# Latent attention in 64x64 score tiles over two banks, and the ternary rows turned in mid-step

**Profiler page.** One profiled execution on the slowest core, in us unless ns is written; L12 is line 12 of the kernel. 1 busy time (PEld: TensorE's weight loads), 2 busy tenths in 40 slices (PEclk: granted clock), 3 DMA queues, 4 the chain that ended last, 5 costly groups with the idle time before them and its releaser, 6 DMA issues.

```text
span 402.7 us, 8366 instructions; the slowest of 8 cores (395.3 to 402.7 us)
## 1 busy us (share of the span) xinstructions
PE 321.2 (80%) x2735; PEld 223.3 (55%) x2735; DVE 275.6 (68%) x690; ACT 258.7 (64%) x676; POOL 200.9 (50%) x233
## 2 busy tenths in 40 slices
PE   0779988613999999157699999999999999988752
PEld 0447556401577776024366667676676767665621
DVE  2278756786497787235576867888888986866564
ACT  0468767415466665025989897979989797986232
POOL 4468865214433330257575757757566574621230
PEclk9999988555799999656999999999999999999885
DMA  4622313481122220000000000000000000000000
GB/s 128 199 61 91 98 50 99 119 251 31 44 52 53 55 44 28 26 13 14 2 15 1 15 0 10 6 3 14 2 15 7 2 9 2 7 2 3 7 7 22
DMA packets 12224, 16.16 MB, mean 40 GB/s; under 512 B 1955, under 2 KB 9254, under 8 KB 12182
## 3 DMA queue, kind: packets, MB, share of 16 engines
q1 hardware_dynamic: 9718, 12.53, 10.5%
q0 software_dynamic: 1248, 2.56, 2.8%
q10 hardware_dynamic: 1216, 0.53, 0.5%
HBM read 13.05 MB, written 2.56 MB: 39 GB/s over the span
## 4 chain that ended last, share of the span: by engine, by line
PE 48%; ACT 18%; issue 12%; DVE 10%; POOL 8%; DMA 4%; ACTq 0%; POOLq 0%; DVEq 0%
POOL perceiver_rnorm L1062 5%; PE bank L1284 4%; ACT probs L1100 4%; PE bank L843 4%; PE bank L844 4%; PE bank L845 4%; PE bank L1321 4%; ACT perceiver_q_diag L1085 3%; PE bank L871 2%; PE bank L1242 2%; ACT perceiver_squares L1111 2%; PE bank L1222 2%; DMA ctx_rows<-ctx 2%; PE bank L1210 2%; PE bank L598 2%
## 5 line engine op out<-in xcount | busy, mean ns | idle before, releaser
L1062 POOL TENSOR_TENSOR perceiver_rnorm<-perceiver_square_sums,half_pow 128x8 f32<-128x8 f32 x48 | 83.0, 1737 | 42.7 <-DVE perceiver_square_sums L1205 42.3
L1205 DVE TENSOR_REDUCE perceiver_square_sums<-perceiver_squares 128x8 f32<-128x512 f32 x48 | 31.5, 681 | 32.8 <-ACT perceiver_squares L1111 32.8
L1100 ACT ACTIVATE probs<-bank,perceiver_neg_peak 128x128 f32<-128x128 f32 x128 | 45.5, 372 | 0.4
L823 POOL DMA_INDIRECT experts_rows_blk<-z_out,row_of x23 | 22.2, 965 | 38.2 <-PE bank L853 26.3
L1321 PE MATMUL bank<-perceiver_kT,perceiver_q_diag 128*128 128x128 f32 x256 | 35.4, 281 | 4.0 <-ACT probs L1100 3.3
L1184 DVE SCALAR_TENSOR_TENSOR perceiver_qk_n<-perceiver_rnorm,bank 128x512 f32<-128x512 f32 x48 | 31.8, 680 | 8.8 <-POOL perceiver_rnorm L1062 8.8
L1111 ACT ACTIVATE perceiver_squares<-bank 128x512 f32<-128x512 f32 x48 | 27.7, 619 | 14.2 <-PE bank L1212 14.2
L1321 PEld LDWEIGHTS bank<-perceiver_kT,perceiver_q_diag 128*128 128x128 f32 x256 | 31.1, 191 | 7.2 <-issue 6.3
L1210 PE MATMUL bank<-w_h,perceiver_z_h 128*128 128x512 bf16 x80 | 31.7, 396 | 2.2 <-POOL perceiver_z_l L1056 2.2
L1211 PE MATMUL bank<-w_l,perceiver_z_h 128*128 128x512 bf16 x80 | 31.6, 395 | 0.0
L1212 PE MATMUL bank<-w_h,perceiver_z_l 128*128 128x512 bf16 x80 | 31.6, 395 | 0.0
(11 more groups left out here) (250 smaller groups left out, 886.6 us busy)
## 6 DMA issues: line engine op xcount, KB each, us to landing
attention_raw<-split_w SPq DMA_DIRECT2D x16, 480.0 KB, 3.5
sorted_y<-experts_rows_blk SPq DMA_DIRECT2D x23, 64.0 KB, 1.5
ternary_raw<-tern_w SPq DMA_DIRECT2D x1, 768.0 KB, 6.5
z_out<-z_rows SPq DMA_DIRECT2D x8, 64.0 KB, 3.2
perceiver_w_out<-perc_out SPq DMA_DIRECT2D x1, 512.0 KB
out<-xres SPq DMA_DIRECT2D x8, 64.0 KB, 1.5
experts_rows_blk<-z_out,row_of POOLq DMA_INDIRECT x23, 2.9
ctx_rows<-ctx ACTq DMA_DIRECT2D x1, 320.0 KB, 8.4
```

The lines of the kernel that those rows point to most:

```text
L1062: pool.tensor_tensor(rnorm[:, b], square_sums[:, b], c.half_pow[:, 0:8], ALU.pow).then_inc(rnorm_done, 1)
L1100: act.activation(probs[:, b, u], ps_s[:, u * P:(u + 1) * P], ACT.Exp, bias=neg_peak[:, b, u:u + 1], accum_out=sums[:, b, u:u + 1]).then_in ...
L1205: dve.reduce_sum(square_sums[:, b], squares[:, b].rearrange("p (h d) -> p h d", d=D1), AX.X).then_inc(reduced, 1)
```

**Starting point.**

| | before |
|---|---|
| time, median of 3 runs | 404.0 us (402.44 to 418.91) |
| profiled execution | 404.54 us |
| span of its slowest core | 402.7 us (395.3 to 402.7 over the cores) |
| TensorE busy (matmul) | 321.2 us, 80% |
| VectorE busy | 275.6 us, 68% |
| ScalarE busy | 258.7 us, 64% |
| GpSimd busy | 200.9 us, 50% |
| chain that ended last | TensorE 48%, ScalarE 18%, issue 12%, VectorE 10%, GpSimd 8%, DMA 4% |

**Task.**

```python
# x: [B=128, S=64, D=128], ctx_1024 the same shape, mask [B, S]
x = x + tanh(g_xattn[0]) * causal_attention(layernorm(x), ctx, ctx)       # 16 heads of 8
x = x + tanh(g_ffn[0])   * mixture_of_experts(layernorm(x))               # 8 experts, 2 chosen
x = x + tanh(g_xattn[1]) * perceiver(ctx, layernorm(x), mask)
x = x + tanh(g_ffn[1])   * ternary_ffn(x)

def perceiver(x, latents, mask):                 # 16 heads of 64, INNER = 1024
    xn, ln = layernorm(x, g, b), layernorm(latents, g, b)
    q = ln @ Wq
    k, v = split(concatenate([xn @ Wkv, ln @ Wkv], axis=1))   # 64 + 64 keys
    qn, kn = rmsnorm(q, qn_g) * 64 ** -0.5, rmsnorm(k, kn_g)  # for each head
    sim = where(mask of the 64 context keys and ones, qn @ kn.T, -max)
    return (softmax(sim) @ v) @ Wout + bout

def bitlinear(x, w):                             # ternary_ffn: silu(gate) * up, then down
    return act_quant(x) @ weight_quant(w).T      # 8 bits for x, -1, 0, 1 for w
```

**Modification.**

- A unit g is now one quarter of the heads (4) and both sequences of the tile. Keys and v are made in two products of 256 columns, one for each sequence, in place of one of 512.
- `q_diag` and its memset go; q is copied once, 128x512, in place of twice 64x512. A score product is 64x64 stationary by 128 columns: two heads (r, upper and lower half of the contraction rows) by two sequences (q, lower and upper half of the output rows), eight of them in a unit. The two r write to two different banks.
- The mask is added ahead of the scores by four products of 128 columns, in place of one of 256 behind them.
- v, the turned probabilities and the output now share one bank. The product for v stands behind that with the probabilities and behind the turn of the keys; it waits for the copy of the output. That copy stands earlier in VectorE's step, v's copy later in ScalarE's.
- In the ternary part the turn of the rows stands in mid-step, its copy at the step's end.

Cut are the lines that only carry these names and counts along (the arguments, `READY`, `kT`'s new shape in its copy) and the old place of the ternary copy.

```diff
@@ -962,16 +962,17 @@
     square_sums = m.sb("square_sums", [P, 3, 8])
     rnorm = m.sb("rnorm", [P, 3, 8])
     qk_n = m.sb("qk_n", [P, 3, HALF])
-    kT = m.sb("kT", [P, 2, 4, P])
-
-    q_diag = m.sb("q_diag", [P, 2, 4, 2, P])
-    v = m.sb("v", [P, 4, HALF])
+    kT = m.sb("kT", [P, 2, 2, 2, P])
+
+    qT = m.sb("qT", [P, 2, 4, P])
+    v = m.sb("v", [P, 4, 2, QUARTER])
     neg_peak = m.sb("neg_peak", [P, 2, 4])
     sums = m.sb("sums", [P, 2, 4])
     rsum = m.sb("rsum", [P, 2, 4])
 
-    ps_kq, ps_s = banks[0:3], banks[3]
-    ps_vp, ps_o, ps_t = banks[5:8]
+    ps_kq, ps_t = banks[0:3], banks[7]
+    ps_vp = ps_o = banks[5]
+    scores = ps_s[:].rearrange("p (r x) -> p r x", r=2)[:, :, 0:2 * P].rearrange("p r (u n) -> p r u n", u=2)
 
     w_in, fetched = m.sem("w_in"), [m.sem(f"fetched{b}") for b in range(FETCH)]
     (context_normed, ready, added, norm_steps, rstd_done, z_done, z_turned, zT_done,
...
@@ -1080,26 +1080,23 @@
                 act.wait_ge(q_turned, pair + 1)
                 if pair >= 2:
                     act.wait_ge(scores_done, 2 * (pair - 1))
-                for h in range(2):
-                    r = slice(h * S, (h + 1) * S)
-                    act.activation(q_diag[r, hb, :, :, h * S:(h + 1) * S],
-                                   ps_t[r, :].rearrange("p (u q n) -> p u q n", u=4, q=2),
-                                   ACT.Identity, scale=qk_gain[r, :]).then_inc(q_copied, 1)
+                act.activation(qT[:, hb].rearrange("p u n -> p (u n)"), ps_t[:], ACT.Identity,
+                               scale=qk_gain[:]).then_inc(q_copied, 1)
             else:
                 copy_keys(act, g)
         if live(s, 7, G):
             g, b = s - 7, (s - 7) % 2
-            act.wait_ge(v_made, g + 1)
-            if g >= 4:
-                act.wait_ge(o_made, g - 3)
-            act.copy(v[:, g % 4], ps_vp[:]).then_inc(v_copied, 1)
             act.wait_ge(peaks_done, g + 1)
             if g >= 2:
                 act.wait_ge(probs_normed, g - 1)
             for u in range(4):
-                act.activation(probs[:, b, u], ps_s[:, u * P:(u + 1) * P], ACT.Exp,
+                act.activation(probs[:, b, u], scores[:, u // 2, u % 2, :], ACT.Exp,
                                bias=neg_peak[:, b, u:u + 1],
                                accum_out=sums[:, b, u:u + 1]).then_inc(probs_done, 1)
+            act.wait_ge(v_made, g + 1)
+            if g >= 4:
+                act.wait_ge(o_made, g - 3)
+            act.copy(v[:, g % 4].rearrange("p b n -> p (b n)"), ps_vp[:]).then_inc(v_copied, 1)
         if live(s, 5, G) and (s - 5) % 2 == 0:
             copy_keys(act, s - 5)
         if live(s, 3, G):
@@ -1133,8 +1130,16 @@
         if live(s, 7, G):
             g, b = s - 7, (s - 7) % 2
             dve.wait_ge(scores_done, g + 1)
-            dve.tensor_reduce(neg_peak[:, b], ps_s[:].rearrange("p (u n) -> p u n", u=4), AX.X,
+            dve.tensor_reduce(neg_peak[:, b].rearrange("p (r u) -> p r u", r=2), scores, AX.X,
                               ALU.max, negate=True).then_inc(peaks_done, 1)
+        if live(s, 9, G):
+            g = s - 9
+            t, quarter = g // 4, g % 4
+            dve.wait_ge(o_made, g + 1)
+            if g % 4 == 0 and t >= 2:
+                dve.wait_ge(y_made, t - 1)
+            dve.tensor_copy(oT[:, t % 2, 2 * quarter:2 * quarter + 2].rearrange("p u b n -> p (u b n)"),
+                            ps_o[:, 0:4 * S]).then_inc(o_copied, 1)
         if live(s, 8, G):
             g, b = s - 8, s % 2
             dve.wait_ge(probs_done, 4 * (g + 1))
@@ -1163,14 +1168,6 @@
                                          xres[:, t, :], ALU.mult, ALU.add).then_inc(added, 1)
                 dve.wait_ge(added, TOP * t + n + 1)
             dve.bn_stats(stats[:, b, :], xres[:, t, :]).then_inc(norm_steps, 1)
-        if live(s, 9, G):
-            g = s - 9
-            t, half, q = g // 4, (g // 2) % 2, g % 2
-            dve.wait_ge(o_made, g + 1)
-            if g % 4 == 0 and t >= 2:
-                dve.wait_ge(y_made, t - 1)
-            dve.tensor_copy(oT[:, t % 2, 4 * half:4 * half + 4, q, :],
-                            ps_o[:, 0:4 * S].rearrange("p (u n) -> p u n", u=4)).then_inc(o_copied, 1)
         if live(s, 4, G):
             g = s - 4
             for keys, n in products(g):
...
@@ -1243,26 +1240,16 @@
                 mm.then_inc(q_turned, 1)
             else:
                 turn_keys(pe, g)
-        if live(s, 7, G):
-            g = s - 7
-            t, half, q = g // 4, (g // 2) % 2, g % 2
-            first = W_KV + INNER + half * HALF
-            if g >= 2:
-                pe.wait_ge(probsT_copied, g - 1)
-            elif g >= 1:
-                pe.wait_ge(v_copied, g)
-            three(pe, ps_vp[:], keys_of(z_h, t, q), keys_of(z_l, t, q), slice(first, first + HALF)).then_inc(v_made, 1)
         if live(s, 9, G):
 
             g, b = s - 9, (s - 9) % 2
             pe.wait_ge(probsT_copied, g + 1)
-            if g >= 1:
-                pe.wait_ge(o_copied, g)
-            for u in range(4):
-                for h in range(2):
-                    mm = pe.matmul(ps_o[h * D1:(h + 1) * D1, u * S:(u + 1) * S],
-                                   v[:, g % 4, u * P + h * D1:u * P + (h + 1) * D1],
-                                   probsT[:, b, u, h * S:(h + 1) * S], start=True, stop=True)
+            for u in range(2):
+                for q in range(2):
+                    for r in range(2):
+                        mm = pe.matmul(ps_o[r * D1:(r + 1) * D1, (2 * u + q) * S:(2 * u + q + 1) * S],
+                                       v[:, g % 4, q, u * P + r * D1:u * P + (r + 1) * D1],
+                                       probsT[:, b, 2 * r + u, q * S:(q + 1) * S], start=True, stop=True)
             mm.then_inc(o_made, 1)
         if live(s, 2, G) and (s - 2) % 4 == 0:
             t, b = (s - 2) // 4, ((s - 2) // 4) % 2
@@ -1286,20 +1273,38 @@
             pe.matmul(ps_t[:, 0:P], c.ones_row[:], b_out[:], start=False, stop=True).then_inc(y_made, 1)
         if live(s, 5, G) and (s - 5) % 2 == 0:
             turn_keys(pe, s - 5)
+        if live(s, 7, G):
+            g = s - 7
+            t, quarter = g // 4, g % 4
+            first = W_KV + INNER + quarter * QUARTER
+            if g >= 2:
+                pe.wait_ge(o_copied, g - 1)
+            elif g >= 1:
+                pe.wait_ge(v_copied, g)
+            for q in range(2):
+                mm = three(pe, ps_vp[:, q * QUARTER:(q + 1) * QUARTER], keys_of(z_h, t, q), keys_of(z_l, t, q),
+                           slice(first, first + QUARTER))
+            mm.then_inc(v_made, 1)
 
     def tensor_rest(pe, s):
         if live(s, 3, G):
             g = s - 3
-            t, half, q = g // 4, (g // 2) % 2, g % 2
+            t, half, quarter = g // 4, (g // 2) % 2, g % 4
             if g % 4 == 0:
                 pe.wait_ge(z_l_done, t + 1)
             for keys, n in products(g):
-                b = n % 3
+                out = ps_kq[n % 3]
                 if n >= 3:
                     pe.wait_ge(kq_normed, n - 2)
-                first = (W_KV if keys else W_Q) + half * HALF
-                x_h, x_l = (keys_of(v, t, q) if keys else latents_of(v, t) for v in (z_h, z_l))
-                three(pe, ps_kq[b][:], x_h, x_l, slice(first, first + HALF)).then_inc(kq_made, 1)
+                if keys:
+                    first = W_KV + quarter * QUARTER
+                    for q in range(2):
+                        mm = three(pe, out[:, q * QUARTER:(q + 1) * QUARTER], keys_of(z_h, t, q), keys_of(z_l, t, q),
+                                   slice(first, first + QUARTER))
+                else:
+                    first = W_Q + half * HALF
+                    mm = three(pe, out[:], latents_of(z_h, t), latents_of(z_l, t), slice(first, first + HALF))
+                mm.then_inc(kq_made, 1)
         if live(s, 8, G):
             g, b = s - 8, s % 2
             pe.wait_ge(probs_normed, g + 1)
@@ -1311,18 +1316,26 @@
         if live(s, 6, G):
 
             g, b = s - 6, s % 2
-            t, q, hb = g // 4, g % 2, (g // 2) % 2
+            t, hb = g // 4, (g // 2) % 2
             if g % 2 == 0:
-                pe.wait_ge(q_copied, 2 * (g // 2 + 1))
+                pe.wait_ge(q_copied, g // 2 + 1)
             pe.wait_ge(kT_copied, g + 1)
             if g >= 1:
                 pe.wait_ge(probs_done, 4 * g)
-            for u in range(4):
-                pe.matmul(ps_s[:, u * P:(u + 1) * P], q_diag[:, hb, u, q], kT[:, b, u],
-                          start=u == 0, stop=False, skip_group_check=True)
-            pe.matmul(ps_s[:].rearrange("p (u n) -> p u n", u=4)[:, :, context_of(q)], c.ones_b[0:1, :],
-                      mask_row[:, 2 * t + q:2 * t + q + 1, :].broadcast_to([1, 4, S]),
-                      start=False, stop=True, skip_group_check=True).then_inc(scores_done, 1)
+            for q in range(2):
```

(38 more changed lines are left out.)

**Estimate beforehand.** TensorE was taken to bound the perceiver loop. Per step, 0.4 us saved less 0.1 for splitting and 0.1 for waiting gave 0.2 to 0.3 us, times 32: 6 to 10 us off 404, so 396 us, 80% range 386 to 408.

**After the run.** The kernel now needs 1.3% more time.

The changed kernel took 408.1 us (median of 4, 407.51 to 409.41) against 403.57 us before, a ratio of 1.013 with a 95% interval of 1.010 to 1.016. It is slower, by some 5 us or 1.3%; a gain of 8 us was forecast. The medians in this document are over all executions, the ratios over the undisturbed ones, and this matters for the kernel with the ternary turn put back (median 411.9 us, but 406.5 and 409.1 us in its two undisturbed executions).

The account below looks back on a forecast made before the run.

Parts of the forecast that it names:

- TensorE sets the pace in the loop: Perceiver loop: TensorE busy 19.67 of 20 us, against 16.58 on ScalarE and 15.91 on VectorE, so its time per step counts.
- The sizes of the products: TensorE, per step: scores from 1.10 to about 0.7 us, mask from 0.28 to 0.25; 0.4 us saved.
- The splitting of keys and v into halves of 256 columns: Key and v products on TensorE: twice the weight loads, taken as 0.1 us a step added, with no row pricing it.
- The rival that the quarter tiles might run only in pairs: Score products: still 1.1 us, some 0.3 us a step lost in all, about 413 us; chance of over 2% slower 0.13.
- the one on what was moved: Shared bank of v, turned probabilities and output: TensorE waits for VectorE's 413 ns output copy, 0.1 us a step on average.
- a filler of it: Key turn on TensorE: fills the wait for the output's copy in steps of one parity; the other idles 0.2 to 0.3 us.
- The ternary part was said to move nothing of weight: Ternary turn, placed at mid-step: claimed to move nothing of weight; no time given.

**Why the prediction was wrong.**

The main cause of the measured outcome is the new order of work (v's product moved behind the output's product and the key turn, the output's copy earlier, v's copy later), not the score tiles and not the shared bank. With the old block-diagonal scores and only the new order and shared bank the kernel took 418.3 us against 403.1; with the same order and separate banks it took 421.5 against 403.8. In tiles with ternary work the order gives back all that the score tiles win, and more.

- That TensorE sets the pace in the loop was right: with the old order (and the ternary part left out) 64x64 scores shortened a tile from 23.14 to 21.43 us, and the starts of the score and mask products account for 1.7 us of that.
- The sizes of the products were nearly right. Scores were put at 0.7 us a step and took 0.67 (1.10 before), the mask at 0.25 and took 0.30 (0.28 before); by their starts the two save 0.42 us a step, where 0.4 was forecast. The splitting of keys and v into halves of 256 columns was put at 0.1 us and cost nothing: six products start 0.11 us apart, three of 512 columns 0.22 us apart. The rival that the quarter tiles might run only in pairs, which had the scores at 1.1 us, falls with their 0.67.
- The Trainium skill, TensorEngine Tiling (Array Packing), section Key Properties, says that different tiles can load weights and multiply in parallel. This trace agrees for the multiplying: sixteen 64x64 score records took 0.67 us where eight of 128x128, each of the same 128 columns, took 1.13 us. One after the other sixteen would take about twice that, an estimate from the eight.
- The step that failed is the one on what was moved. It priced one wait, that of v's product for the output's copy, at 0.1 us a step, and called the key turn a filler of it. That wait costs 0.02 us a step: with the new order and separate banks a tile is only 0.07 or 0.08 us shorter. The key turn is no filler, it waits itself. Every turn of q, of k and of the rows, and the output projection, go through one bank that ScalarE must empty in between. The old order had v's product and the output's between two uses of it, 0.65 and 0.62 us; the new one only the output's, against a copy of 0.6 to 0.7 us and its hand-over. With the old scores, whose copy of q takes 1.39 us, the wait of the key turn grew from 0.22 to 0.87 us. With the new ones every step loses 0.22 us there, and the turn of the probabilities another 0.27 us in the steps of one parity, since v is made and copied later. Four times 0.22 and twice 0.27, less 0.13 because the turn of q waits less for ScalarE (0.65 us in place of 0.78), is 1.29 us, and two more differences of 0.13 us, one each way, cancel; measured without the ternary part, new order against old, is 22.73 - 21.43 = 1.30 us, of the 1.71 us won.
- The ternary part was said to move nothing of weight, and its interplay with the order was not priced. In tiles with ternary work ScalarE has its two 512-wide functions ahead of the key copy, and the output projection, no longer preceded by v's product, waits 1.0 us for it (0.3 before). With the old scores the new placing costs 26.33 - 23.82 = 2.5 us on such a tile against 24.92 - 23.14 = 1.8 on one without. The moved ternary turn, which was to move nothing of weight, adds 25.23 - 24.84 = 0.4 us by itself, on every core of one execution of each kernel, and 1.3 us over the loop's last six intervals (the total times don't resolve it).
- So through kernels that differ by one step each, a tile with ternary work goes as 23.82 + 2.5 for the placing - 1.5 for the scores (26.33 to 24.84) + 0.4 for the ternary turn = 25.2 us. The loop's seven intervals sum to 4.0 us more than before, and it starts 1.5 us earlier. Some 2.5 us more lie behind the loop's last tile. In the changed kernel that stretch took 37.7 us on cores with a granted clock of 0.78 or 0.81 there and 40.3 or 40.4 us on those with 0.68, so length and clock go together within one execution. But the slowest core took 39.3 us at 0.75 where 0.76 went with 36.9 us before the change, so the mean clock of the stretch does not explain the 2.5 us by itself, and their cause stays open. At 0.78 or 0.79 the new order alone did not lengthen the stretch: it took 37.1 us with the old scores, and 36.8 us with the new scores and the ternary turn put back, as before the change. Which of the three moves (TensorE's, VectorE's, ScalarE's) carries how much of the order's cost was not run by itself either; the timeline points to TensorE's for most of it.
- The Trainium skill, TensorEngine Tiling (Array Packing), section PSUM Bottleneck, says that tiling speeds up TensorE but not the emptying of PSUM. The trace agrees in part. The key copy still takes 0.59 us (0.60 before), and most of the waits that grew are for ScalarE's copies out of PSUM. But with the old order the same tiles and the same copies (the ternary part left out) gave the whole 1.7 us a tile, so here the order made the copies a bottleneck and not the faster products alone.

**What to carry to other kernels.**

Each engine here works through a fixed order. In it a piece of work that waits for nothing is worth more than its time when it covers the copy between two uses of a bank: v's product, 0.65 us, did so. Before moving such a piece, list for each bank its uses in order and what stands between each two, and compare that with the copy's time. When a rewrite needs a new order (here because a ninth bank was missing), price the order alone, with the old arithmetic: here it cost 15 us (418.3 against 403.1), and the new arithmetic, worth 1.7 us on each of eight tiles with the old order, could not pay for it. And read lengths tile by tile, with the granted clock beside them: the total times did not resolve the 0.4 us a tile of the moved ternary turn, and the stretch behind the loop differed by 2.7 us between cores of one execution.

**What the runs showed of the hardware.**

- Four 64x64 tiles on different quarters of the array work together in float32: sixteen records of 128 columns took 0.67 us from first start to last end, and the next product started 0.60 us after the first.
- Cutting a bf16 product of 512 columns into two of 256 with twice the weight loads was free: 0.11 us from start to start, where the products of 512 start 0.22 us apart.
- Busy time hides part of each wait: the modelled ends of the products overlap the next starts, by 0.07 us where the output's product, shown with 0.69 us, is followed by the next after 0.62. Starts, not busy times, show what a step costs.
